# An adaLN block on one core: the second norm's power in halves, and batch 0 normalised by ScalarE alone

## The diff under test

GpSimd computes the second norm's power in two halves of 4 columns instead of one of 8, each counted by itself, and ScalarE waits for the count of the half that it normalises. ScalarE normalises both halves of batch 0 in the first norm, after the modulation rows of batch 0; VectorE's loop over the second half is replaced by a wait for ScalarE. The counts that other waits use are moved accordingly.

```diff
-        FIRST_RSTD = [1, 2, 4, 5]
-        SECOND_RSTD = [3, 6, 7, 8]
+        FIRST_RSTD = [1, 2, 5, 6]
+        SECOND_RSTD = [3, 7, 9, 11]
...
@@ GpSimd
             power(0, 1, 0, STEPS, FIRST_VAR[1])
-            power(1, 0, 0, STEPS, SECOND_VAR[0])
+            power(1, 0, 0, HALF, SECOND_VAR[0])
+            power(1, 0, HALF, HALF)
             power(0, 2, 0, STEPS, FIRST_VAR[2])
             for b in range(1, B):
                 if b == 1:
                     power(0, 3, 0, STEPS, FIRST_VAR[3])
-                power(1, b, 0, STEPS, SECOND_VAR[b])
+                power(1, b, 0, HALF, SECOND_VAR[b])
+                power(1, b, HALF, HALF)
                 if b + 1 < B:
                     late_norm(b + 1)
...
@@ ScalarE
                 for hf in range(2):
                     norm(1, lambda j: xn[:, hf * HALF + j, :], lambda j: hs[:, b, hf * HALF + j, :], b, hf * HALF, HALF,
-                         SECOND_RSTD[b]).then_inc(xn_ready, 1)
+                         SECOND_RSTD[b] + hf).then_inc(xn_ready, 1)
...
                 if b == 1:
                     first_norm(0, 0)
+                    first_norm(0, 1)
                 act.wait_ge(mod_mm, b + 1)
...
-                     2 * B + k + 1).then_inc(xhat3_ready, 1)
+                     3 * B + k + 1).then_inc(xhat3_ready, 1)
...
@@ VectorE
             second = slice(HALF, STEPS)
-            dve.wait_ge(rstd_ready, FIRST_RSTD[0])
-            for j in range(HALF, STEPS):
-                ins = dve.tensor_scalar(xhat[:, j, :], xs[:, 0, j, :], neg_mean[:, 0, 0, j:j + 1],
-                                        rstd[:, 0, 0, j:j + 1], ALU.add, ALU.mult)
-            order.after(ins)
+            dve.wait_ge(xhat_ready, 2)
             dve.wait_ge(mod_ready, 1)
...
-                        dve.wait_ge(xhat_ready, H_READY[b][hf] if b < 2 else b + 2)
+                        dve.wait_ge(xhat_ready, H_READY[b][hf] + 1 if b < 2 else b + 3)
...
-            dve.wait_ge(rstd_ready, 2 * B + UNITS)
+            dve.wait_ge(rstd_ready, 3 * B + UNITS)
```

## The program it belongs to

```python
def _layernorm(x, axis=-1, eps=1e-05):
    m = jnp.mean(x, axis=axis, keepdims=True)
    v = jnp.var(x, axis=axis, keepdims=True)
    return (x - m) / jnp.sqrt(v + eps)
...
    h = _layernorm(x, axis=-1) * (1 + ca) + sa
    x = x + ga * _L0_attn_ref(h, ...)      # second norm, W_in, conv, scan, gate, W_out
    h = _layernorm(x, axis=-1) * (1 + cb) + sb
    x = x + gb * _L0_ffn_ref(h, ...)       # router, top-k, experts, scatter
...
    def _L0_attn_ref(...):
        xn = _layernorm(x, ln_gamma, ln_beta)
        xz = jnp.einsum('bld,ed->ble', xn, W_in)
        x_part, z = jnp.split(xz, 2, axis=-1)
        x_conv = jax.nn.silu(_causal_depthwise_conv(x_part, conv_w, conv_b))
```

## Where the time went without the edit

| | |
|---|---|
| median of 3 runs | 191.28 us (190.69 to 193.85) |
| profiled execution | 191.39 us, its span 189.6 us |
| TensorE | 88% of the span busy |
| VectorE (DVE) | 77% |
| ScalarE (ACT) | 58% |
| GpSimd (POOL) | 51% |
| granted TensorE clock, mean | 0.987 of full speed |

### One profiled run, no edit

The page is one execution under the profiler, slowest core; times in us unless marked ns, Lnnn a source line. Parts: engine busy times, 40 slices in busy tenths (PEclk is TensorE's granted clock), DMA queues, the critical chain, the costliest instruction groups (busy, mean ns, idle before and its releaser), DMA issues.

```text
span 189.6 us, 4066 instructions
## 1 busy us (share of the span) xinstructions
PE 167.0 (88%) x1404; PEld 118.9 (63%) x1404; DVE 145.2 (77%) x450; ACT 110.4 (58%) x259; POOL 95.8 (51%) x105
## 2 busy tenths in 40 slices
PE   0697599999999799999789999997989799899991
PEld 0473364664654476499668784343647798899991
DVE  4599999999999679969999996798598734242091
ACT  3287789999987955370579977440433453543200
POOL 5574759509514000293999995000678875673300
PEclk9999999999999999999999999999699999999998
DMA  5969840000000000002673324780111122117647
GB/s 147 350 213 247 268 133 0 0 0 0 2 3 0 0 0 0 3 2 86 196 276 114 114 111 156 253 252 6 27 44 47 50 45 42 17 19 220 226 169 278
DMA packets 15076, 19.51 MB, mean 103 GB/s; under 512 B 2512, under 2 KB 9936, under 8 KB 15056
## 3 DMA queue, kind: packets, MB, share of 16 engines
q1 hardware_dynamic: 13968, 17.94, 29.4%
q0 software_dynamic: 1088, 1.31, 3.8%
HBM read 12.69 MB, written 6.55 MB: 102 GB/s over the span
## 4 chain that ended last, share of the span: by engine, by line
PE 36%; DVE 30%; issue 13%; POOL 9%; DMA 5%; ACT 3%; SPq 1%; POOLq 0%; DVEq 0%; ACTq 0%
DVE conv L1200 10%; PE bank L1097 9%; POOL gate_z L499 6%; DVE st L1174 6%; PE bank L1116 5%; PE bank L995 4%; PE bank L1081 3%; DMA xs<-in_x 3%; DVE mean_var L1179 2%; PE bank L981 2%; DVE hs L1239 2%; PE bank L907 2%; POOL rstd L410 2%; PE bank L879 2%; DVE hs L1237 2%
## 5 line engine op out<-in xcount | busy, mean ns | idle before, releaser
L410 POOL TENSOR_TENSOR rstd<-var,minus_half 128x8 f32<-128x8 f32 (+1 forms) x16 | 21.8, 1360 | 28.0 <-DVE var L1182 23.0
L1200 DVE SCALAR_TENSOR_TENSOR conv<-over_u,vec,conv 128x127 f32<-128x127 f32 (+5 forms) x48 | 35.0, 775 | 0.5
L499 POOL DMA_INDIRECT gate_z<-norm_rows,slot_row x16 | 17.1, 1069 | 20.8 <-DVE slot_row L1408 16.2
L764 PE MATMUL bank<-win_t,ident 128*128 128x128 f32 (+1 forms) x86 | 26.4, 442 | 0.0
L764 PEld LDWEIGHTS bank<-win_t,ident 128*128 128x128 f32 x86 | 13.5, 201 | 9.3 <-issue 9.0
L542 ACT ACTIVATE xhat<-hs,neg_shift,rstd 128x128 f32<-128x128 f32 x28 | 11.5, 482 | 10.5 <-POOL neg_shift L412 9.3
L879 PE MATMUL bank<-xn_t,win_t 128*128 128x512 f32 x32 | 16.2, 613 | 1.0 <-ACT xn_t L567 1.0
L995 PE MATMUL bank<-over_w,y 128*128 128x128 f32 x128 | 16.3, 281 | 0.7 <-DVE y L1330 0.7
L1097 PE MATMUL bank<-gate_z,conv 128*128 128x128 bf16 x288 | 16.4, 219 | 0.0
L995 PEld LDWEIGHTS bank<-over_w,y 128*128 128x128 f32 x128 | 15.0, 191 | 2.3 <-DVE y L1330 1.3
L1097 PEld LDWEIGHTS bank<-gate_z,conv 128*128 128x128 bf16 x288 | 16.2, 98 | 0.2 <-issue 0.2
(11 more groups left out here) (232 smaller groups left out, 383.8 us busy)
## 6 DMA issues: line engine op xcount, KB each, us to landing
experts<-in_w SPq DMA_DIRECT2D x24, 128.0 KB, 3.0
norm_rows<-xhat SPq DMA_DIRECT2D x8, 256.0 KB, 2.1
sum_rows<-hs SPq DMA_DIRECT2D x8, 256.0 KB, 2.4
hs<-sum_rows SPq DMA_DIRECT2D x8, 256.0 KB, 6.0
out<-hs SPq DMA_DIRECT2D x7, 256.0 KB, 2.6
xs<-in_x SPq DMA_DIRECT2D x3, 512.0 KB, 6.4
over_u<-in_w SPq DMA_DIRECT2D x9, 128.0 KB, 2.3
over_c<-in_w SPq DMA_DIRECT2D x6, 128.0 KB, 2.8
```

The lines of the kernel that those rows point to most:

```text
L410: ins = pool.tensor_tensor(r, var[:, kind, b, j0:j0 + n], minus_half[:, 0:n], ALU.pow)
L499: pool.indirect_dma_start(out=picked[:, t // B, t % B, :], out_offset=None, in_=norm_rows, in_offset=bass.IndirectOffsetOnAxis(ap=slot_row ...
L764: pe.matmul(dest[:, 0:n], ident[:, :], win_t[:, 0:n], start=True, stop=True)
L1200: ins = dve.scalar_tensor_tensor(out=out, in0=seen, scalar=tap, in1=out, op0=ALU.mult, op1=ALU.add)
```

## On the chip

The kernel now needs 1.2% less time.

The changed kernel takes 189.41 us (median of 20 runs) against 191.43 us before (20 runs), 2.0 us less. The ratio is 0.9883, 95% interval 0.9860 to 0.9907, which is 2.2 us; it leaves out the slow runs, among them three of the 20 after, at a mean clock of 0.973.

What follows compares the result with a forecast made beforehand. The prediction saw waits on VectorE until 56.4 us, then GpSimd, ScalarE and TensorE. Batch 3's second norm beginning 1.6 us earlier, near 57.6 us, gave 191.3 - 1.6 = 189.7 us, between 188.3 and 191.4 us.

Steps and rivals of the forecast that it cites:

- VectorE's chain leads to batch 3's power, and 2.1 us taken off it shorten it by only 0.8 us: VectorE holds the waits from 8.7 to 56.4 us; losing 2.11 us, it reaches batch 3's variance about 0.8 us earlier.
- ScalarE's second conv write: In batch 0, the first convolution tap, begun at 28.62 us, needs this write, ending at 28.15 us; most of 2.11 us is lost.
- ScalarE has the idle time to swallow four more tiles: Tiles cost about 1.6 us; idle 0.56, 1.17 and some 0.4 us absorb them; batch 0's second norm begins near 20.0 us.
- The halves take ScalarE's wait for batch 3 away almost entirely: At batch 3's second norm, first half's power costs 1.02 us instead of 1.67 us; the 1.28 us wait goes almost entirely.
- The start near 57.6 us: ScalarE, free some 0.5 us earlier, begins batch 3's second norm near 57.6 us, 1.6 us before 59.21 us.
- the shift: GpSimd's shift for the first half of batch 3 takes up to 1.0 us when VectorE runs beside it.
- the 1.6 us that I summed: Forecast gain at the start of batch 3's second norm, 57.6 against 59.21 us, taken off the whole time.
- TensorE carries the shift to the end: From batch 3's second norm on, TensorE carries the 1.6 us earlier start to the end: 189.7 us.
- The way to a slower kernel, the added tiles passed on whole by ScalarE: Matrix-power chain passes on 1.6 us; ScalarE carries it to batch 3 without payback: 192.3 us; over 2% slower, chance 0.04.

## Afterwards

### Why the prediction was right, and where two of its steps missed

The kernel became 2.0 us faster (ratio 0.9883) because ScalarE begins the second norm of the last batch, batch 3, at 57.19 us instead of 59.21 us, no longer waiting for GpSimd's power and shift (1.28 us before), and TensorE carries that to the end. With the power in halves alone the kernel took 189.79 us and that norm began at 57.98 us; with ScalarE normalising all of batch 0 alone, 190.34 us and 58.36 us (191.26 us before, beside both). So the halves are the larger part, and once ScalarE normalises batch 0 they count in the last batch only: with that normalisation, halves in batch 3 and whole powers in the others, the kernel took 188.98 us at a ratio of 0.9884, like the whole change.

- **VectorE's chain leads to batch 3's power, and 2.1 us taken off it shorten it by only 0.8 us: right in size, incomplete in cause.** The variance of batch 3 came at 55.40 us instead of 56.29 us, 0.9 us earlier. I gave one limit, ScalarE's second conv write, for which the first convolution tap waits. There was a second one that I overlooked. Freed of its norm, VectorE began to modulate batch 0 at 12.48 us and ran into GpSimd's modulation of the other half, so its instruction took 1.74 us instead of 0.69 us. After that it came to the taps at 27.64 us, just behind the conv write, which ended at 26.76 + 0.79 = 27.55 us. With GpSimd's multiplication left out, VectorE was 0.86 us earlier, then waited 0.91 us for the conv write, and the norm of batch 3 began no earlier (47.96 us behind ScalarE's first norm, 47.92 us with the multiplication). So the limit that I named is real, and the collision costs nothing only because it ends where that limit lies.
- **ScalarE has the idle time to swallow four more tiles: right.** I put batch 0's second norm near 20.0 us; it began at 19.92 us, against 20.50 us. The matrix powers behind the added tiles did begin later (first step at 15.15 us instead of 13.80 us), but of those 1.35 us only 0.69 us reached batch 1's first norm (16.68 us, 15.99 before), as the 0.56 us that ScalarE had waited there for GpSimd took up most of the rest. The wait of 1.17 us behind that norm took up the 0.69 us and left the gain of 0.58 us.
- **The halves take ScalarE's wait for batch 3 away almost entirely: right. The start near 57.6 us: missed by a term too large, the shift.** The first half's power took 1.03 us, as the halves of the third norm had shown before (1.02 us each). For its shift I allowed up to 1.0 us, what the shift of eight columns took at this place before. It took 0.20 us, so GpSimd was ready at 56.79 us and not near 57.6 us. What then set the start was ScalarE's own stream: it reached the norm at 57.19 us, and had last stood idle at 54.17 us, 0.90 us for TensorE's matmuls of batch 2. That 0.4 us is the gap between the 1.6 us that I summed and the 2.0 us that came.
- **TensorE carries the shift to the end: right.** Its first matmul of batch 3 began 2.05 us earlier, and the medians differ by 2.02 us. In the two traces the lead was still 1.94 us at 134 us.
- **The way to a slower kernel, the added tiles passed on whole by ScalarE: did not happen.** ScalarE's stream was 0.58 us early, not late, at batch 0's second norm, and came free 0.66 us early for batch 3's (57.28 us, 57.94 before). The price that I gave, 192.3 us, does not follow from the rows either: ScalarE had 1.28 us of idle time before batch 3's norm, and of a delay of 1.6 us only 0.3 us would have come through, which gives an estimate of 191.6 us.

What stays open: the profile with the halves alone shows TensorE near its lower clock from 22 to 24 us (granted clock 0.52), and there ScalarE's stream lost the 0.66 us that it had gained. It is not in every execution with the halves alone: of the 12, two had a mean clock of 1.0 and took 189.37 and 189.81 us, close to the median of 189.79 us. Why the clock fell stays open.

### What to carry to other kernels

When several engines feed one norm, look for the consumer that waits last, at the last batch, and shorten what it waits for there: giving its first half early was worth 1.5 us with the chain ahead of it unmoved. Work taken off the engine with the longest chain is worth only the distance to the next limit, here 0.9 of the 2.1 us of a norm that another engine took over, so price the next limit first, and ask which instruction of another engine the freed one will now run beside. When two such gains end at one start, the consumer's own stream bounds them together: here the producer's result came 2.3 us earlier and the consumer began 2.0 us earlier.

### What the runs showed of the hardware

The timeline of GpSimd and VectorE after, around 12.4 us:

```profile
12.40 1.27 POOL L446 TENSOR_TENSOR hs<-hs,over_mod 128x512 f32<-128x512 f32 x1
12.48 1.74 DVE L1222 TENSOR_TENSOR hs<-xhat,over_mod 128x512 f32<-128x512 f32 x1
```

GpSimd's instruction began first and kept its usual 1.27 us, while VectorE's, of two tensor operands, grew from 0.69 to 1.74 us and ended 0.55 us after it. With GpSimd's multiplication left out, GpSimd was done before, and VectorE's took 0.69 us. The other order shows in the kernel before:

```profile
30.37 1.01 DVE L1200 SCALAR_TENSOR_TENSOR conv<-over_u,vec,conv 128x768 f32<-128x768 f32 x1
30.45 1.00 POOL L412 TENSOR_TENSOR neg_shift<-neg_mean,rstd 128x8 f32<-128x8 f32 x1
```

GpSimd's shift of eight columns took 0.20 us at 20.26 us, and here 1.00 us: it began 0.08 us behind a tap instruction of VectorE and ended just behind it, at 31.45 us. The Trainium skill, page "SBUF — State Buffer", section "Who interferes with whom", states that a VectorE instruction with two SBUF inputs contends with a GpSimd instruction that reads SBUF, and that the one issued second waits for the first. These rows agree with it. GpSimd's power reads SBUF too, and two rows of the kernel before do not fit:

```profile
13.48 1.65 POOL L410 TENSOR_TENSOR rstd<-var,minus_half 128x8 f32<-128x8 f32 x1
14.41 0.69 DVE L1223 TENSOR_TENSOR hs<-xhat,over_mod 128x512 f32<-128x512 f32 x1
```

VectorE's modulation began 0.93 us behind the power, ran inside it, and took its usual 0.69 us. So the wait shows here for GpSimd's addition and its shift, not for its power.

A short GpSimd instruction between longer ones of VectorE took 0.2 us or 1 us by where it fell. Halving the power alone moved the first shift of batch 3 from 58.12 to 57.46 us, and it took 0.20 us instead of 1.00 us. In the whole change it falls at 56.59 us, at the border of two taps:

```profile
55.57 1.15 DVE L1203 SCALAR_TENSOR_TENSOR conv<-over_u,vec,conv 128x896 f32<-128x896 f32 x1
...
56.75 0.48 DVE L1203 SCALAR_TENSOR_TENSOR conv<-over_u,vec,conv 128x254 f32<-128x254 f32 x1
```

It took 0.20 us there too; the second half's took 0.39 us.
